# Routed experts: rows and gates through memory by indirect transfers instead of selection matmuls

## The diff under test

Rows of tokens are laid out by slot in a table `xs` in memory. The table is filled with finite values and an out-of-range token number during the attention stage. After routing, 12 indirect transfers on GpSimd's queue write each token's row, number and gates to its three slots, two of them in each of six pieces of the shared experts. A unit then loads its 128 rows by one plain transfer, and TensorE turns them (`turn_rows`, 4 transposes). The shared result, with the input and the biases, is stored before the loop, and each unit's rows, scaled by their gates, are added to it in memory by an indirect transfer. `gather`, `scatter`, `pick` and `put` go. The hidden values, turned rows and results get a second bank, and `up` of a unit is issued ahead of `down` of the unit before.

```diff
+            def fill_slots(b, n):
+                at = NBLK * b + n
+                sp.dma_start(xs...[bass.ds(at, 1), :, :]..., io["m1"][0]...[0:S // 2, 0:per_fill]).then_inc(slots_filled, 16)
...
+            sp.wait_ge(slots_filled, 16 * FILL)
+            sp.wait_ge(pool_zeroed, 1)
+            sp.dma_start(xs.rearrange("(p u) d -> p u d", u=UNITS)[:, :, D:D + 1], nowhere[:, :].bitcast(F32).unsqueeze(2),
+                         allow_slow_non_contiguous=True).then_inc(slots_filled, 16)
...
             with sp.Fori(0, pairs) as i:
-                for s in range(2):
-                    load_unit(i, s)
-            load_unit(pairs, 0)
-            for t in range(B):
-                sp.wait_ge(sum_added, t + 1)
-                sp.dma_start(io["out"][t], xn[:, t, :]).then_inc(out_stored, 16)
+                e = expert(i, 1)
+                load_up(i, 1, e)
+                sp.wait_ge(turned, 2 * i + 1)
+                load_rows(2 * i + 2, 0)
+                reload_down(i, 1, e, 2 * i - 1)
+                e = expert(i + 1, 0)
+                load_up(i + 1, 0, e)
+                sp.wait_ge(turned, 2 * i + 2)
+                load_rows(2 * i + 3, 1)
+                reload_down(i + 1, 0, e, 2 * i)
...
# GpSimd, behind the low parts of piece n
+                if DISPATCH_AT <= n < DISPATCH_AT + B * TOP1 // 2:
+                    pool.wait_ge(slots_filled, 16 * (FILL + 1))
+                    pool.wait_ge(rows_made, 3)
+                    pool.wait_ge(slot_ready, 1)
+                    for j in range(2 * (n - DISPATCH_AT), 2 * (n - DISPATCH_AT) + 2):
+                        t, c = divmod(j, TOP1)
+                        nc.gpsimd.indirect_dma_start(
+                            out=xs, out_offset=bass.IndirectOffsetOnAxis(ap=slot_i[:, c, t:t + 1], axis=0),
+                            in_=row_src[:, t, :], in_offset=None).then_inc(dispatched, 16)
...
+            def unit_out(i, s):
+                pool.wait_ge(y_copied, 2 * i + s + 3)
+                nc.gpsimd.tensor_tensor(ended[:, 3 + s, 0:1], ended[:, 0, 0:1], ended[:, 0, 0:1], ALU.mult)
+                pool.wait_ge(out_stored, 16 * B + 32 * i + 16 * s)
+                nc.gpsimd.tensor_tensor(ended[:, 5 + s, 0:1], ended[:, 0, 0:1], ended[:, 0, 0:1], ALU.mult).then_inc(y_free, 1)
+                nc.gpsimd.indirect_dma_start(
+                    out=rows_out, out_offset=bass.IndirectOffsetOnAxis(ap=meta[:, s, 0:1].bitcast(I32), axis=0),
+                    in_=y_sb[s], in_offset=None, bounds_check=T - 1, oob_is_err=False,
+                    compute_op=ALU.add).then_inc(out_stored, 16)
...
# ScalarE
+            def unit_rows(i, s, bank):
+                act.wait_ge(turned, 2 * i + s + 1)
+                nc.scalar.activation(xg[s], ps[:, bank, :].rearrange("p (k s) -> p k s", s=P), ACT.Copy).then_inc(xg_ready, 1)
+            def unit_meta(i, s):
+                act.wait_ge(y_free, 2 * i + s + 1)
+                nc.scalar.dma_start(meta[:, s, :], xs...[bass.ds(2 * i + s, 1), :, D:ROW]...).then_inc(meta_loaded[s], 16)
+            def unit_scaled(i, s):
...
+                act.wait_ge(meta_loaded[s], 16 * i + 16)
                 act.wait_ge(piece_down, FC1 * (SH1 + 2 * i + s + 1))
+                nc.scalar.activation(y_sb[s], ps[:, Y_BANK[s], :], ACT.Copy, scale=meta[:, s, bass.ds(e + 1, 1)])\
+                    .then_inc(y_copied, 1)
...
# TensorE
+            pe.wait_ge(slot_ready, 2)
+            turn_rows(0, 1, 3)
+            turn_rows(1, 1, 2)
+            pe.wait_ge(h1_gelu, PIECES)
+            up(0, 0)
             down_shared(PIECES - 1)
+            for t in SUM_ORDER:
+                nc.tensor.matmul(ps[:, 4 + t, :], gatesT[:, S * t:S * t + S], b2_1, start=False, stop=True)\
+                    .then_inc(sum_ready, 1)
...
             with pe.Fori(0, pairs) as i:
-                pe.wait_ge(put_ready, 2 * i + 1)
-                turn_pick(1, 3)
-                pe.wait_ge(xg_ready, 2 * i + 2)
-                up(0, i)
-                pe.wait_ge(put_ready, 2 * i + 2)
-                down(0, i)
-                up(1, i)
-                scatter(0, i)
-                gather(i + 1, 0)
-                down(1, i)
-                gather(i + 1, 1)
-                turn_pick(0, 0)
-                scatter(1, i)
...
+                up(i, 1)
+                pe.wait_ge(sum_added, B)
+                turn_rows(0, i + 2, TURNED_BANK[0])
+                down(i, 0)
+                up(i + 1, 0)
+                turn_rows(1, i + 2, TURNED_BANK[1])
+                down(i, 1)
+            down(pairs, 0)
```

More of the change, by code:

```diff
@@ L48 @@
 PIECES = SH1 * FC1
-RANK_AT, GATHER_AT = PIECES // 4, PIECES // 2 + 1
+RANK_AT, DISPATCH_AT = PIECES // 4, PIECES // 2
 PAIRS = (T * TOP1 // P + E1 + 1) // 2
 UNITS = 2 * PAIRS + 2
+ROW = D + 1 + E1
+NOWHERE = 1 << 20
+FILL = NBLK * (B - 1)
 LN_EPS = 1e-5
@@ L161, in build @@
             u1_hi, u1_lo = sb_r("u1_hi", [P, 2, KC, P]), sb_r("u1_lo", [P, 2, KC, P])
-            d1_hi, d1_lo = sb_r("d1_hi", [P, 2, D]), sb_r("d1_lo", [P, 2, D])
+            late.enter_context(nc.sbuf_tensor("arena_104", [P, 8 * 256], F32))
             x1_hi, x1_lo = sb_r("x1_hi", [P, KC, T]), sb_r("x1_lo", [P, KC, T])
             late.enter_context(nc.sbuf_tensor("arena_128", [P, 8 * 256], F32))
[L165 to L168, removed]
+            hU_hi, hU_lo = sb_r("hU_hi", [P, 2, FC1, P]), sb_r("hU_lo", [P, 2, FC1, P])
+            late.enter_context(nc.sbuf_tensor("arena_152", [P, 16 * 256], F32))
+            d1_lo = sb_r("d1_lo", [P, 2, D])
         with ExitStack() as routed:
@@ L172, in sb_u @@
                 return routed.enter_context(nc.sbuf_tensor(name, shape, F32R))
-            routed.enter_context(nc.sbuf_tensor("arena_to_40", [P, 40 * 256], F32))
-            hU_hi, hU_lo = sb_u("hU_hi", [P, FC1, P]), sb_u("hU_lo", [P, FC1, P])
-            routed.enter_context(nc.sbuf_tensor("arena_to_96", [P, 48 * 256], F32))
+            routed.enter_context(nc.sbuf_tensor("arena_to_96", [P, 96 * 256], F32))
             dU_hi, dU_lo = sb_u("dU_hi", [P, FC1, D]), sb_u("dU_lo", [P, FC1, D])
@@ L245, in build @@
         m2 = [kb(64, FC1, D), kb(16, FC1, D)]
-        h1 = kb(128, 2, T)
+        h1 = kb(152, 2, T)
         gatesT = kb(36, T)
         ended = kb(38, UNITS, E1)
[L249 to L252, removed]
+        slots = kb(80, UNITS)
+        hU = kb(128, 2 * FC1, P)
+        xr = [arena[:, 156 * 256 + ROW * s:156 * 256 + ROW * (s + 1)] for s in range(2)]
+        xg = [kb(161 + 2 * s, KC, P) for s in range(2)]
+        y_sb = [kb(152 + 2 * s, D) for s in range(2)]
+        row_src = kb(84, B, ROW)
+        SUM_ORDER = (1, 0, 2, 3)
+        H_BANK, TURNED_BANK, Y_BANK = (0, 2), (4, 5), (6, 7)
+        xs = nc.dram_tensor("slot_rows", (UNITS * P, ROW), F32).ap()
         x_loaded = [sem(f"x_loaded{t}") for t in range(B)]
-        small_loaded, rows_loaded, late_loaded, bo_loaded = (sem(n) for n in ("small_loaded", "rows_loaded", "late_loaded", "bo_loaded"))
+        small_loaded, rows_loaded, late_loaded = (sem(n) for n in ("small_loaded", "rows_loaded", "late_loaded"))
         wq_loaded, wk_loaded, wv_loaded, wo_loaded = (sem(f"w{c}_loaded") for c in "qkvo")
@@ L264, in build @@
         x_biased = sem("x_biased")
-        fold_ready, w_hi_ready, wk_split, wv_split = (sem(n) for n in ("fold_ready", "w_hi_ready", "wk_split", "wv_split"))
+        w_hi_ready, wk_split, wv_split = (sem(n) for n in ("w_hi_ready", "wk_split", "wv_split"))
         q_ready, q_evac = sem("q_ready"), sem("q_evac")
@@ L314, in build @@
         m2_loaded = [sem(f"m2_loaded{i}") for i in range(2)]
[L315 to L319, removed]
+        gatesT_psum, gate_ready = sem("gatesT_psum"), sem("gate_ready")
+        ranked, plan_ready, slots_ready = sem("ranked"), sem("plan_ready"), sem("slots_ready")
+        slots_filled, slot_ready, dispatched = (sem(n) for n in ("slots_filled", "slot_ready", "dispatched"))
+        xr_loaded = [sem(f"xr_loaded{i}") for i in range(2)]
+        turned, xg_ready = sem("turned"), sem("xg_ready")
+        y_copied, unit_rest = sem("y_copied"), sem("unit_rest")
+        meta_loaded = [sem(f"meta_loaded{i}") for i in range(2)]
+        y_free, rows_made = sem("y_free"), sem("rows_made")
         h1_ready, h1_gelu = sem("h1_ready"), sem("h1_gelu")
-        y_hi_ready, y_ready, sum_ready, sum_added = sem("y_hi_ready"), sem("y_ready"), sem("sum_ready"), sem("sum_added")
+        sum_ready, sum_added = sem("sum_ready"), sem("sum_added")
         pool_zeroed = sem("pool_zeroed")
@@ L648, in _ @@
             pairs = pool.value_load(plan[0:1, UNITS:UNITS + 1], min_val=1, max_val=PAIRS)
-            unit_rest(0, 0)
-            with pool.Fori(0, pairs) as i:
-                unit_rest(i, 1)
-                unit_rest(i + 1, 0)
+            rows_out = io["out"].rearrange("b s d -> (b s) d")
+            for j, t in enumerate(SUM_ORDER):
+                pool.wait_ge(sum_added, j + 1)
```

(173 more changed lines are left out.)

115 lines of the change are left out of this document (65 added, 50 removed).

## The program it belongs to

```python
def _L1_ffn_ref(x, sW1, sb1, sW2, sb2, rW1, rb1, rW2, rb2, gW, gb):
    E_ROUTER = 15; TOP_K = 3          # D_MODEL 512, hidden width 1024 of a routed expert
    def _expert_stack(x, W1, b1, W2, b2):
        h = gelu(einsum('btd,edf->ebtf', x, W1) + b1, approximate=False)
        return einsum('ebtf,efd->ebtd', h, W2) + b2
    shared_enc = _expert_stack(x, sW1, sb1, sW2, sb2).sum(0)
    weights = softmax(x @ gW + gb)
    topv, topi = top_k(weights, TOP_K)
    gated = (one_hot(topi, E_ROUTER) * topv[..., None]).sum(axis=-2)
    router_out = _expert_stack(x, rW1, rb1, rW2, rb2)
    router_enc = einsum('ebtd,bte->btd', router_out, gated)
    return shared_enc + router_enc + x
```

## Where the time went without the edit

| | |
|---|---|
| time, median of 3 runs (lowest to highest) | 1497.81 us (1495.68 to 1498.03) |
| the profiled execution's own time | 1497.84 us |
| its span in the trace | 1496.0 us |
| PE busy | 1424.0 us (95%) |
| VectorE, ScalarE, GpSimd busy | 768.6, 643.1, 394.4 us |
| PE busy from 1200 to 1400 us (five stretches of 40 us) | 40.00 us in each |
| weight loads of 2 MB in the whole run | 42, 8.7 us from issue to landing |

### Its profile

How to read it: one execution, slowest core, us unless ns; L and a number is a source line. 1 busy time by engine, 2 the same in 40 slices (tenths; PEclk the granted TensorE clock), 3 DMA queues, 4 the chain that set the end, 5 groups by cost and what they waited for, 6 DMA issues and landing times.

```text
span 1496.0 us, 23553 instructions
## 1 busy us (share of the span) xinstructions
PE 1424.0 (95%) x9288; PEld 1065.4 (71%) x9288; DVE 768.6 (51%) x1175; ACT 643.1 (43%) x1113; POOL 394.4 (26%) x220
## 2 busy tenths in 40 slices
PE   8999999999999999999967999989899999999998
PEld 5876678667876787664434588435688899998997
DVE  4327732583348441773484455673340455655653
ACT  3226822484228621680352244022344445454553
POOL 3310022001210030103333376110476333433342
PEclk9999999999999999999988999999899999999999
DMA  7200130004000300301042011202011766666760
GB/s 240 74 1 2 34 138 0 1 2 142 28 1 2 114 28 0 149 20 32 5 169 113 1 57 57 113 0 113 1 60 54 281 236 264 229 230 255 259 263 31
DMA packets 25056, 142.04 MB, mean 95 GB/s; under 512 B 4416, under 2 KB 12736, under 8 KB 14608
## 3 DMA queue, kind: packets, MB, share of 16 engines
q1 hardware_dynamic: 24976, 140.87, 25.5%
HBM read 135.62 MB, written 1.05 MB: 91 GB/s over the span
## 4 chain that ended last, share of the span: by engine, by line
PE 77%; issue 10%; DVE 7%; ACT 3%; POOL 2%; DMA 0%; ACTq 0%; SPq 0%; POOLq 0%; DVEq 0%
PE ps L1469 42%; PE ps L1434 24%; PE ps L1520 5%; PE ps L1809 3%; PE ps L1842 2%; ACT arena L715 1%; DVE stats L965 1%; DVE arena L1291 1%; POOL x_lo L563 1%; PE ps L1448 1%; ACT arena L720 1%; PE ps L1815 0%; DVE amax L1147 0%; DVE arena L1138 0%; PE ps L1639 0%
## 5 line engine op out<-in xcount | busy, mean ns | idle before, releaser
L1434 PE MATMUL ps<-arena 128*32 128x128 f32 (+3 forms) x4104 | 345.2, 332 | 12.6 <-DVE arena L1138 4.1
L1434 PEld LDWEIGHTS ps<-arena 128*32 128x32 f32 (+2 forms) x4104 | 244.1, 148 | 98.4 <-issue 75.9
L644 POOL TENSOR_TENSOR dU_lo<-arena,dU_hi 128x1024 fp32r<-128x1024 f32 x38 | 110.1, 2915 | 205.0 <-ACT dU_hi L930 205.0
L1045 DVE CUSTOM_DVE_ANT_0 arena<-ps,mask 128x2048 f32<-128x2048 f32 x64 | 146.3, 2286 | 24.8 <-issue 24.8
L512 POOL TENSOR_TENSOR c_lo<-arena,c_hi 128x2048 fp32r<-128x2048 f32 x9 | 41.5, 4607 | 406.0 <-ACT c_hi L693 390.7
L720 ACT ACTIVATE arena<-arena,negm 128x2048 f32<-128x2048 f32 x64 | 128.2, 2003 | 31.7 <-DVE negm L1049 31.7
L1520 PE MATMUL ps<-ident,arena 128*128 128x128 f32 x1024 | 132.2, 279 | 7.6 <-DVE arena L1027 3.1
L1027 DVE COPY arena<-ps 128x512 f32<-128x512 f32 x64 | 44.3, 692 | 173.3 <-PE ps L1469 173.3
L1520 PEld LDWEIGHTS ps<-ident,arena 128*128 128x128 f32 x1024 | 109.5, 141 | 31.7 <-issue 11.6
L715 ACT ACTIVATE arena<-ps 128x512 f32<-128x512 f32 x160 | 91.2, 590 | 48.7 <-PE ps L1520 48.4
L1469 PE MATMUL ps<-wv_hi,c_hi 128*128 128x512 f32 x256 | 101.0, 395 | 2.3 <-issue 2.3
(11 more groups left out here) (276 smaller groups left out, 2545.1 us busy)
## 6 DMA issues: line engine op xcount, KB each, us to landing
arena<-in_m SPq DMA_DIRECT2D x42, 2048.0 KB, 8.7
arena<-in_ctx SPq DMA_DIRECT2D x9, 1024.0 KB, 4.8
arena<-in_w SPq DMA_DIRECT2D x8, 1024.0 KB, 6.9
xn<-in_ctx SPq DMA_DIRECT2D x7, 1024.0 KB, 4.8
arena<-in_mask SPq DMA_DIRECT2D x4, 1024.0 KB, 7.2
arena<-in_wqkv SPq DMA_DIRECT2D x1, 3072.0 KB, 16.3
arena<-in_wm SPq DMA_DIRECT2D x1, 2048.0 KB, 8.4
x<-in_x SPq DMA_DIRECT2D x4, 256.0 KB, 3.6
```

Of the source, the lines that this page charges most:

```text
L644: nc.gpsimd.tensor_tensor(dU_lo[:, 2 * q:2 * q + 2, :], m2[s][:, 2 * q:2 * q + 2, :], dU_hi[:, 2 * q:2 * q + 2, :].bitcast(F32), ALU.subtr ...
L1045: nc.vector.tensor_tensor_reduce(out=sp_[s], in0=ps[:, 0:NBLK, :].rearrange("p a b -> p (a b)"), in1=mask[:, :], scale=1.0, scalar=-3e38, ...
L1434: return nc.tensor.matmul(out, lhsT, rhs, start=(k == 0), stop=(k == n - 1))
```

## Forecast, written ahead of the run

The prediction took TensorE to bound the routed loop. From 1497.8 us it took 78 us of gains and added 11 us for transfers and dispatch: about 1431 us, range 1415 to 1453 us.

## Timing with the edit

Change in run time: -3.8%.

The kernel after takes 1441.27 us (median of 4 runs, 1438.96 to 1441.57) against 1497.36 us before: a ratio of 0.9624, 95% interval 0.9607 to 0.964. So 56 us were gained where 67 were forecast. The profiled execution took 1438.96 us and its span is 1437.2 us; it is the shortest of the four, 2.3 us under their median.

A forecast was written before the change was run, and what follows sets the result against it.

The forecast's parts named there:

- A unit falls from 16.8 to 13.1 us: Routed loop: without scatter and gather a unit takes about 13.1 us, 3.74 less; over 19 units 71 us.
- The sum of the durations that stay: Routed loop: TensorE is never idle, so a unit lasts as long as its remaining parts, about 13.1 us.
- Transfers come level with TensorE at 375 GB/s: Routed loop: 4.7 to 5.0 MB a unit take 12.6 to 13.3 us; TensorE idles 0.3 us more, 6 us.
- The rival, a queue that gives no more than 228 GB/s: Routed loop: a 5.0 MB unit takes 22 us, kernel near 1590 us; slower by over 0.2% had chance 0.05.
- The order of the other engines: Routed loop: low parts are made while the next unit's up runs, so down gets no new wait; no cost.
- 3 us off at the end: Kernel's end: one indirect addition in memory replaces the last scatter of 2.11 us and the bias matmuls, saving 3 us.
- The first gather saves 3.8 us: Shared stage: the first pair's gather, two halves of 1.91 us, goes, giving 3.8 us more.
- the dispatch costs 5: Shared stage: GpSimd's used-up slack in six pieces and the first rows' return from memory cost 5 us together.
- the forecast use of GpSimd: Shared stage: two indirect transfers beside three tiles use up GpSimd's slack for six pieces; part of the 5 us.
- a wait for the first rows from memory: Before the first up: the first rows must come back from memory; part of the 5 us.
- 3.74 us off 19 units: Routed loop: scatter and gather leave each of 19 units, 71 us in all.

## Looking back

### Why the prediction was right on a unit of the loop and 10 us too low

The main cause of the gain of 56 us is that 3.7 us of TensorE's matmuls (`gather` and `scatter`, which moved rows of tokens by 0/1 matrices) left every unit of a loop that TensorE bounds, and that the new order leaves TensorE no wait in their place. Here a unit is up to 128 tokens of one expert, `up` is its first layer and `down` its second, and a low part is what remains of float32 weights or hidden values when their high part is taken off. Both halves of the cause were shown. With matmuls of the same widths put back on unused data the kernel took 1504.9 us, and a unit 16.8 us where the kernel before takes 16.9. With the new rows and banks, but each unit's first layer right ahead of its own second layer as before, it took 1515.9 us. And the old kernel with nearly all of its gather and scatter matmuls taken out took 1468.5 us: 68 us of matmuls had gone, and 28 us of time.

- **A unit falls from 16.8 to 13.1 us.** On average over 16 units it fell from 16.9 to 13.1. The sum of the durations that stay was the right term, as TensorE is busy in every microsecond from 1180 to 1400 us. The prediction gave the new order one sentence; it carries as much as the matmuls do.
- **Transfers come level with TensorE at 375 GB/s and cost 0.3 us a unit, 6 us in all.** They cost nothing: TensorE has no idle time in the loop, with the DMA engines busy for 0.95 of the time and moving 353 GB/s. With one more megabyte a unit the queue gave 403 GB/s and a unit took 14.3 us. The rate worked out from a partly busy queue was 7% too low, and the margin is by estimate about 1.7 us a unit (353 x 13.1 / 403 is 11.4). The rival, a queue that gives no more than 228 GB/s, falls with it.
- **The order of the other engines leaves the second layer no new wait, as the low parts are made while the next unit's first layer runs.** This is the main step that failed. It holds for every unit but the last, behind which no first layer runs. That unit's second layer took 12.2 us instead of 5.5, so 6.7 us were lost once. With VectorE alone on its low parts it took 10.4, of which 1.8 us are a lower clock in that run (7.3 us of matmuls instead of 5.5).
- **3 us off at the end.** The stretch behind the last second layer fell from 10.2 to 9.6 us only. The eight bias matmuls that left it (3.45 us there) stand in front of the loop now, at 3.4 us: they moved, and the prediction counted them as gone. The indirect addition and its completion last nearly as long as the scatter, sum and store that they replace.
- **The first gather saves 3.8 us, and the dispatch costs 5.** The stage came out at +0.6 us where +1.2 were forecast. Of the two costs behind the 5 us, only the forecast use of GpSimd showed: with two indirect transfers in it a shared piece took 6.2 us on GpSimd, where TensorE needs 5.5. The other, a wait for the first rows from memory, did not: TensorE turned them right behind its matmuls. With part of that work on VectorE the stage got 4.9 us shorter.

On the profiled executions the span fell by 58.8 us: 59.1 in the loop and 0.6 at the end, less 1.0 ahead of the loop. The forecast had 65 for the loop (71 less 6), 3 for the end and 1.2 lost.

The 59.1 us of the loop are made up as follows. The 18 units from one second layer's end to the next lost 3.87 us each, 69.7 us, and a wait of 1.0 us that the first unit had in the kernel before is gone. Against that stand 6.7 us for the last unit, 3.4 for the bias matmuls and 1.3 for turning the first pair's rows and copying them, in all 59.3. The forecast took 3.74 us off 19 units. That counts one `scatter` and one half `gather` twice, 3.7 us: the last `scatter` was taken off again at the end, and the first pair's two half gathers by themselves. It left out the 6.7, 3.4 and 1.3 us, and put down 6 us for transfers that cost nothing. That the loop still came out within 6 us is partly luck, as the 6 us for transfers nearly made up for the 6.7 of the last unit.

Another 2.3 us are the distance of the profiled execution from the median. With the dispatch and the last unit eased the kernel took 1433.8 us, 3 us from the forecast.

### What to carry to other kernels

Where one engine is busy in every microsecond, work taken from it counts in full only if nothing had been hidden under that work: list the chains that it covered, and see what covers them in the new order. An order that issues one stage ahead pays for it once, at the end, where two late stages meet; count the last turn by itself. A transfer rate worked out from a partly busy queue is a guess; an added load that nothing uses measures the margin.

### What the runs showed of the hardware

- **VectorE and GpSimd on the same kind of operation.** A VectorE subtraction of 128x1024 from two tiles in SBUF took 1.22 us in the mean while GpSimd made no such tiles, and 5.45 us while GpSimd made two (5.25 us together). VectorE's record ends 1.1 us after GpSimd's, so it looks blocked and not slowed. The Trainium skill, "SBUF — State Buffer", section "Who interferes with whom", states that a VectorE instruction with two SBUF inputs contends with a GpSimd instruction that reads SBUF; by its section "Summary: rules for kernel authors", the one that issues second blocks until the first finishes. The trace agrees that VectorE is held, but not on how long: it issued at 1418.90, GpSimd's first instruction ended at 1419.89, and VectorE ended only 1.1 us after GpSimd's second, which ran from 1420.45 to 1423.26. The measurement decides: here the block lasted over two GpSimd instructions.
- **The clock behind a short wait.** With the old order put back TensorE stood still for 2.2 us in a unit. Behind that the granted clock was 0.50 (1.2 of 2.4 GHz) for 2 us and 0.64 for the next 2, and the second layer took 7.1 us instead of 5.5; the unit got 4.0 us longer. Not every such wait had this price. In the kernel after TensorE waited 3.1 us ahead of its last second layer and the granted clock stayed at 1.00; with VectorE alone on the low parts of that unit, the same wait was followed by 0.50 to 0.67. With most gather and scatter matmuls taken out of the old kernel, waits of 1.7 and 2.0 us left it at 1.00 from 1300 to 1343 us.
- **The rate of the transfers.** With the extra load the DMA engines moved 405 GB/s on average from 1200 to 1400 us, busy all the time. The Trainium skill, "DMA: Bandwidth & Descriptors", section "Bandwidth", has 425 GB/s for 16 MB on one core with its neighbour idle; the trace is 5% under it, with loads of 2, 1 and 0.26 MB and indirect additions mixed.
- **Indirect transfers.** One write of 128 rows by index held GpSimd for about 1 us. An indirect addition has a record of 1.57 us; in the busy loop it landed 9.2 us after its issue (median), and no wait in the loop is put down to it.
